# An attention stage on five engines: nine transposes per pair, subtraction on GpSimd, value copies on VectorE, sums last

### What is the reference?

```python
scores = jnp.einsum('bqhd,bkhd->bhqk', q, k) / math.sqrt(float(DH))
mask = jnp.tril(jnp.ones((S, S), dtype=scores.dtype))
scores = scores * mask
scores = jnp.where(scores == 0, -jnp.inf, scores)
attn = jax.nn.softmax(scores, axis=-1)
out = jnp.einsum('bhqk,bkhd->bqhd', attn, v).reshape(B, S, D)
return out @ W_o.T
```

### What was edited?

The probabilities get a new layout with gaps that are cleared once: the 69 keys of a late slot and the 24 keys of an early one stand together in 120 columns, and the two 48-key slots of a pair of halves in 112. One transpose then turns both, so that there are nine instead of eighteen per pair, in three groups; ScalarE still makes six copies of them. GpSimd subtracts the maximum, besides scaling. VectorE copies the values out of PSUM instead of ScalarE, after the maxima, and its sums and reciprocal of the older pair come at the end of its step. The exponential becomes three instructions, the second masking pass four. The transposes now use fixed banks: groups 0 and 1 bank 0, group 2 and the product with V bank 1.

```diff
+LONG, MIDDLE = 3 * P // 4 + KEYS[0], P // 2
+SPREAD = 2 * 3 * (LONG + MIDDLE)
...
-    GROUPS = [(o, k) for o in range(2) for k in range(3)]
+    TURNS = [[(0, 2, 0), (0, 0, 3 * P // 4)], [(1, 2, 0), (1, 0, 3 * P // 4)], [(0, 1, 0), (1, 1, MIDDLE)]]
...
-        probs = [*(env["store"][:, n * 2 * WIDTH:(n + 1) * 2 * WIDTH].rearrange("p (o c) -> p o c", o=2) for n in range(2)),
-                 sb(ctx, "probs2", [P, 2, WIDTH])[:, :, :]]
+        probs = [env["store"][:, 0:SPREAD], *(sb(ctx, f"probs{n}", [P, SPREAD])[:, :] for n in (1, 2))]
         p_t = [env["W12"][0][0:S, E * 2 * HID - (n + 1) * TURNED:E * 2 * HID - n * TURNED] for n in range(2)]
-        row_max = sb(ctx, "row_max", [P, 2, SLOTS])
+        row_max = [sb(ctx, f"row_max{n}", [P, 2, SLOTS]) for n in range(2)]
...
+        def longs(tile):
+
+            return tile[:, 0:6 * LONG].rearrange("p (o j c) -> p o j c", o=2, j=3)
+
+        def middles(tile):
+
+            return tile[:, 6 * LONG:SPREAD].rearrange("p (j o c) -> p o j c", o=2, j=3)
+
+        def spread_out(tile, k):
+
+            if k == 1:
+                return middles(tile)[:, :, :, 0:KEYS[1]]
+            return longs(tile)[:, :, :, 0:S] if k == 2 else longs(tile)[:, :, :, LONG - KEYS[0]:LONG]
...
-        def turned_bank(s, r):
-
-            return ring[(7 * s + (r + 1 if r else 0)) % 2]
-
-        def sums_bank(s):
-
-            return ring[(7 * s + 1) % 2][:, 0:4 * SLOTS * ROWS].rearrange("p (i u q) -> p i u q", i=2, u=DK)
+        def turned_bank(r):
+
+            return ring[(0, 0, 1)[r]]
+
+        sums = ring[1][:, 0:4 * SLOTS * ROWS].rearrange("p (i u q) -> p i u q", i=2, u=DK)
...
+            for n in range(3):
+
+                pool.memset(longs(probs[n])[:, :, :, S:LONG - KEYS[0]], 0.0).then_inc(gaps_cleared, 1)
+                pool.memset(middles(probs[n])[:, :, :, KEYS[1]:MIDDLE], 0.0).then_inc(gaps_cleared, 1)
             pool.wait_ge(pt_cleared, 2)
+            pool.wait_ge(gaps_cleared, 6)
 
             def body(s, active):
+                if active(1):
+                    m = s - 1
+                    pool.wait_ge(max_done, m + 1)
+                    for k in range(3):
+                        last = pool.tensor_tensor(spread_out(probs[m % 3], k), spread_out(probs[m % 3], k),
+                                                  over_keys(row_max[m % 2], k), ALU.subtract)
+                    last.then_inc(shifted, 1)
                 if active(2):
                     m = s - 2
                     pool.wait_ge(inv_done, m + 1)
                     for k in range(3):
-                        last = pool.tensor_tensor(by_slot(probs[m % 3], k), by_slot(probs[m % 3], k),
+                        last = pool.tensor_tensor(spread_out(probs[m % 3], k), spread_out(probs[m % 3], k),
                                                   over_keys(inv_sum[m % 2], k), ALU.mult)
                     last.then_inc(probs_ready, 1)
...
                 def copy_turned(r):
-                    m, (o, k) = s - 3, GROUPS[r]
-                    act.wait_ge(pt_done, 6 * m + r + 1)
+                    m = s - 3
+                    act.wait_ge(pt_done, 3 * m + r + 1)
                     if r == 0:
                         after(act, o_done, m - 1)
                         if m == 0:
                             act.wait_ge(pt_cleared, 2)
-                    at = (o * SLOTS + 3 * k) * P
-                    act.activation(p_t[m % 2][0:KEYS[k], at:at + 3 * P], turned_bank(s, r)[0:KEYS[k], 0:3 * P],
-                                   ACT.Copy).then_inc(pt_copied, 1)
+                    for o, k, first in TURNS[r]:
+                        at = (o * SLOTS + 3 * k) * P
+                        last = act.activation(p_t[m % 2][0:KEYS[k], at:at + 3 * P],
+                                              turned_bank(r)[first:first + KEYS[k], 0:3 * P], ACT.Copy)
+                    last.then_inc(pt_copied, 1)
 
                 if active(0):
                     copy_projected(0)
                 if active(2):
                     m = s - 2
                     act.wait_ge(shifted, m + 1)
-                    act.activation(probs[m % 3], probs[m % 3], ACT.Exp, scale=float(DH) ** -0.5).then_inc(exp_done, 1)
+                    for k in range(3):
+                        last = act.activation(spread_out(probs[m % 3], k), spread_out(probs[m % 3], k), ACT.Exp,
+                                              scale=float(DH) ** -0.5)
+                    last.then_inc(exp_done, 1)
...
                     m = s - 3
                     copy_turned(1)
-                    act.wait_ge(v_done, m + 1)
-                    after(act, o_done, m - 1)
-                    for i in range(2):
-                        last = act.activation(
-                            v_sb[2 * (m % 2) + i][:, :, 0:4:3, :].rearrange("p (k g) i d -> p k g i d", k=2),
-                            ps_v[:, i, :, :].rearrange("p k (g i d) -> p k g i d", i=2, d=DH), ACT.Copy)
-                    last.then_inc(v_copied, 1)
-                    for r in range(2, 6):
-                        copy_turned(r)
+                    copy_turned(2)
...
                 def turn(r):
-                    m, (o, k) = s - 3, GROUPS[r]
+                    m = s - 3
                     if r == 0:
                         pe.wait_ge(probs_ready, m + 1)
-                        after(pe, pt_copied, 6 * m - 1)
-                    elif r == 2:
+                        pe.wait_ge(gaps_cleared, 6)
+                        after(pe, pt_copied, 3 * m - 1)
+                    elif r == 1:
+                        pe.wait_ge(pt_copied, 3 * m + 1)
+                    else:
+                        after(pe, pt_copied, 3 * m)
                         after(pe, o_copied, m)
-                    else:
-                        pe.wait_ge(pt_copied, 6 * m + max(r - 1, 1))
                     for j in range(3):
-                        at = OFFSETS[k] + j * KEYS[k]
-                        mm = pe.transpose(turned_bank(s, r)[0:KEYS[k], j * P:(j + 1) * P],
-                                          probs[m % 3][:, o, at:at + KEYS[k]], ident[:, :])
+                        at, width = (6 * LONG + 2 * j * MIDDLE, MIDDLE + KEYS[1]) if r == 2 else ((3 * r + j) * LONG, LONG)
+                        mm = pe.transpose(turned_bank(r)[0:width, j * P:(j + 1) * P],
+                                          probs[m % 3][:, at:at + width], ident[:, :])
                     mm.then_inc(pt_done, 1)
...
                     pe.wait_ge(v_copied, m + 1)
-                    pe.wait_ge(pt_copied, 6 * m + 6)
+                    pe.wait_ge(pt_copied, 3 * m + 3)
...
                     turn(1)
                     values()
-                    for r in range(2, 6):
-                        turn(r)
+                    turn(2)
...
+                if active(1):
+                    dve.wait_ge(zero_marked, m + 1)
+
+                    after(dve, pt_done, (m - 2) * 3)
+                    for k, which in ((0, slice(0, 2)), (2, slice(0, 2)), (1, 0), (1, 1)):
+                        last = dve.scalar_tensor_tensor(spread_out(x, k)[:, which], by_slot(masked, k)[:, which], MASKED,
+                                                        by_slot(ps_s[m % 2], k)[:, which], ALU.mult, ALU.add)
+                    last.then_inc(masked_done, 1)
+                if active(1):
+                    dve.wait_ge(masked_done, m + 1)
+                    after(dve, shifted, m - 1)
+                    for k in range(3):
+                        last = dve.tensor_reduce(row_max[m % 2][:, :, 3 * k:3 * k + 3], spread_out(x, k), AX.X, ALU.max)
+                    last.then_inc(max_done, 1)
+                if active(3):
+                    m = s - 3
+                    dve.wait_ge(v_done, m + 1)
+                    after(dve, o_done, m - 1)
+                    for i in range(2):
+                        last = dve.tensor_copy(
+                            v_sb[2 * (m % 2) + i][:, :, 0:4:3, :].rearrange("p (k g) i d -> p k g i d", k=2),
+                            ps_v[:, i, :, :].rearrange("p k (g i d) -> p k g i d", i=2, d=DH))
+                    last.then_inc(v_copied, 1)
                 if active(2):
                     e, y = s - 2, probs[(s - 2) % 3]
                     dve.wait_ge(exp_done, e + 1)
                     for k in range(3):
-                        last = dve.tensor_reduce(row_sum[:, :, 3 * k:3 * k + 3], by_slot(y, k), AX.X, ALU.add)
+                        last = dve.tensor_reduce(row_sum[:, :, 3 * k:3 * k + 3], spread_out(y, k), AX.X, ALU.add)
                     last.then_inc(sum_done, 1)
-                if active(1):
-                    dve.wait_ge(zero_marked, m + 1)
-
-                    after(dve, pt_done, (m - 2) * 6)
-                    dve.scalar_tensor_tensor(x, masked[:, :, :], MASKED, ps_s[m % 2][:, :, 0:WIDTH], ALU.mult,
-                                             ALU.add).then_inc(masked_done, 1)
-                if active(2):
```

(14 more changed lines are left out.)

### What does the profiler show before the change?

How to read it: one execution, slowest core, us unless ns; L and a number is a source line. 1 busy time by engine, 2 the same in 40 slices (tenths; PEclk the granted TensorE clock), 3 DMA queues, 4 the chain that set the end, 5 groups by cost and what they waited for, 6 DMA issues and landing times.

```text
span 868.3 us, 26794 instructions
## 1 busy us (share of the span) xinstructions
PE 817.6 (94%) x9851; PEld 714.4 (82%) x9852; DVE 433.0 (50%) x1332; ACT 508.1 (59%) x1302; POOL 404.8 (47%) x465
## 2 busy tenths in 40 slices
PE   6999989999999998987989999999999999999994
PEld 5999767777777775746989999999999999999994
DVE  3565588788888885787912222222222222222221
ACT  2565468888888887461955555555555555555550
POOL 2343322222222222440056666666666666666653
PEclk9999999999999999998999999999999999999997
DMA  9430103121100000468013333233223323333332
GB/s 313 131 115 13 49 3 113 34 65 35 41 11 17 16 3 3 161 223 336 29 44 51 51 50 49 49 49 49 49 43 49 48 46 48 48 49 49 49 45 25
DMA packets 44088, 57.53 MB, mean 66 GB/s; under 512 B 7744, under 2 KB 37056, under 8 KB 44000
## 3 DMA queue, kind: packets, MB, share of 16 engines
q0 software_dynamic: 17024, 20.25, 14.9%
q1 hardware_dynamic: 24224, 33.70, 11.8%
q10 hardware_dynamic: 2752, 2.37, 0.9%
HBM read 34.60 MB, written 19.41 MB: 62 GB/s over the span
## 4 chain that ended last, share of the span: by engine, by line
PE 51%; DVE 2%; DMA 1%; issue 0%; POOL 0%; POOLq 0%; DVEq 0%
PE ps_h L1366 31%; PE ps_y L1375 15%; PE ps_xt_moe L1356 2%; PE ps_h L1340 1%; PE ps_y L170 1%; DMA out<-y_sb,dest 0%; DMA x_in<-normed_rows,source_i 0%; DVE at_row L1211 0%; POOL out L1126 0%; DVE running L1178 0%; DVE work L1192 0%; DVE slot_f L1193 0%; DVE dense L1219 0%; DVE in_tile L1208 0%; DVE tile_expert L1216 0%
## 5 line engine op out<-in xcount | busy, mean ns | idle before, releaser
L1366 PE MATMUL ps_h<-x_t,w_tile 128*128 128x128 f32 x2432 | 284.0, 275 | 0.0
L1366 PEld LDWEIGHTS ps_h<-x_t,w_tile 128*128 128x128 f32 x2432 | 277.6, 192 | 0.1
L1258 DVE TENSOR_TENSOR hidden_t<-gated,ps_h 128x512 f32<-128x512 f32 x76 | 52.1, 686 | 247.0 <-PE ps_h L1366 247.0
L1302 ACT ACTIVATE w_tile<-W 128x1024 f32 x152 | 152.4, 1049 | 25.6 <-issue 25.5
L1375 PE MATMUL ps_y<-W,hidden_t 128*128 x608 | 143.7, 379 | 0.0
L1126 POOL DMA_INDIRECT out<-y_sb,dest x76 | 123.3, 1622 | 31.1 <-issue 24.2
L1296 ACT ACTIVATE x_t<-ps_xt_moe 128x256 f32<-128x256 f32 x76 | 29.1, 383 | 173.3 <-PE ps_xt_moe L1356 173.3
L1112 POOL DMA_INDIRECT prob_in<-prob_rows,prob_at x76 | 76.9, 1012 | 92.6 <-DVE weight L1267 83.4
L1375 PEld LDWEIGHTS ps_y<-W,hidden_t 128*128 128x128 f32 x608 | 109.8, 190 | 11.8
L610 POOL TENSOR_TENSOR store<-store,inv_sum 128x144 f32<-128x144 f32 (+2 forms) x66 | 44.2, 698 | 120.0 <-DVE inv_sum L823 120.0
L641 ACT ACTIVATE W<-ring 24x384 f32<-24x384 f32 (+2 forms) x192 | 86.1, 481 | 8.9 <-PE ring L736 8.4
(11 more groups left out here) (176 smaller groups left out, 1379.8 us busy)
## 6 DMA issues: line engine op xcount, KB each, us to landing
W<-w SPq DMA_DIRECT2D x24, 512.0 KB, 5.7
W<-patches SPq DMA_DIRECT2D x19, 384.0 KB, 6.4
out<-store SPq DMA_DIRECT2D x35, 128.0 KB, 1.8
normed_rows<-store SPq DMA_DIRECT2D x35, 128.0 KB, 1.7
c_swap<-c_t SPq DMA_DIRECT2D x32, 69.8 KB, 2.1
rows<-txt ACTq DMA_DIRECT2D x3, 512.0 KB, 19.4
prob_in<-prob_rows,prob_at POOLq DMA_INDIRECT x76, 2.4
out<-y_sb,dest POOLq DMA_INDIRECT x76, 3.8
```

The costliest lines, as they stand in the source:

```text
L1258: dve.tensor_tensor(hidden_t[1 - par][:, :, :].rearrange("p c t -> p (c t)"), gated[:, :], ps_h[1 - par][:, 1, :], ALU.mult).then_inc(hidd ...
L1302: last = act.activation(w_tile[par][:, k, :], W12[k][:, bass.ds(expert * (2 * HID), 2 * HID)], ACT.Copy)
L1366: mm = pe.matmul(ps_h[1 - par][:, half, c * P:(c + 1) * P], w_tile[1 - par][:, k, half * HID + c * P:half * HID + (c + 1) * P], x_t[1 - pa ...
```

### How long did it take before?

| what | before |
|---|---|
| median of 3 runs | 871.18 us (870.76 to 873.78) |
| profiled execution, its own time | 870.1 us |
| profiled execution, span of the trace | 868.3 us |
| TensorE (PE) busy, whole span | 817.6 us, 94% |
| ScalarE (ACT) busy | 508.1 us, 59% |
| VectorE (DVE) busy | 433.0 us, 50% |
| GpSimd (POOL) busy | 404.8 us, 47% |
| granted TensorE clock, mean | 0.987 |

### What was expected?

A chain within one attention step, from first transposes to GpSimd's scaling, was taken as the bound: 7.73 against 7.21 us, 0.52 us over some 31 steps gives 16 us, gap clearing perhaps 1 more, 888 us in all (877 to 903).

### What happened to the run time?

Change in run time: +5.8%.

| what | after |
|---|---|
| median of 4 runs | 919.79 us (919.13 to 926.17) |
| ratio to the kernel before (871.67 us beside it) | 1.0576, 95% interval 1.0546 to 1.0607 |
| profiled execution, span of the trace | 917.4 us |
| TensorE (PE) busy, whole span | 840.1 us, 92% |
| ScalarE (ACT) busy | 506.6 us, 55% |

TensorE has fewer instructions and yet more busy time. The page of the kernel after shows why, in its 40 slices of the span: the last line is the granted clock in tenths.

What follows compares the result with a forecast made beforehand.

Steps and rivals of the forecast that it cites:

- the loop: Attention step: first transposes through values, value copies, sums, reciprocal and scaling to the next transposes, 7.73 us against 7.21 us.
- this term: Attention steps: 0.52 us more per step over some 31 steps gives 16 us.
- TensorE's wait: Attention step: TensorE will sit idle before its first transposes; no size or further cost was given.
- by busy time alone: Attention step after the change: counting only the engines' work, it would drop to roughly 6.5 us.
- nearly whole: Attention step before the change: TensorE and ScalarE were said to fill its 7.21 us almost completely.
- the strongest rival: Follow-up with value copies on ScalarE: nine fewer transposes drop the clock, 885 us or more; no chance given.
- The forecast's upper range: Attention on VectorE: GpSimd's subtraction may hold up the value copies, pushing the time upwards; range to 903 us.
- the way to a faster kernel: TensorE ends the values 0.6 us sooner, loop about 7.1 us, time 865 us; chance of faster 0.09.

### Why was the prediction wrong: the loop was right, the clock was left out?

The kernel became slower, as was forecast, but at 919.8 us instead of 888 (877 to 903).

**Right: a loop sets the step.** The forecast was that sums behind the value copies close a loop, from the first transposes over the values, their copies on VectorE, the sums, the reciprocal and GpSimd's scaling to the next step's transposes, of 7.73 us against a step of 7.21 us. Its links add up to the measured step: 3.42 us on TensorE from the first transposes to the end of the values, 0.75 for the copies, 1.14 sums, 0.27 reciprocal, 1.90 scaling, and some 0.14 of hand-overs less overlaps make 7.62 us. With the clock held up by two useless products per step, the step stayed at 7.62 us and the 31 steps between the first and the last scaling took 14.9 us more than before; the forecast for this term was 16 us. That the two are so close is partly luck: a step grew by 0.41 us, not by the 0.52 us of the forecast, which over 31 steps gives 12.7 us, and the rest arises where the pipeline fills and drains. With the value copies alone moved back to ScalarE the sums no longer waited, the step fell to 7.03 us, and the kernel took 870.25 us, as long as before.

**Wrong: TensorE's wait was taken to cost its own length only.** The forecast said that TensorE would sit idle before its first transposes, and gave that no further price. It also reckoned with less idle time than there was: by busy time alone it put a step at roughly 6.5 us, but the work of TensorE was about 5.9 us (7.62 less waits of 1.37 and 0.38). ScalarE, too, did not fill the old step nearly whole, as the forecast had it: it had been busy for 167.2 of 200 us. In the changed kernel TensorE stood still for 1.32 to 1.37 us there in each step at full clock, and also about 0.4 us ahead of projections, which need the value copies' bank. In several stretches of attention the granted clock then went from 1.00 to 0.50, that is from 2.4 to 1.2 GHz; one of them lasted from about 168 to 219 us, another only from about 281 to 287 us. At half clock TensorE was the limit itself and a step took 10.4 us instead of 7.62. This is the main cause of the measured outcome: two products per step that compute nothing, put into that wait, held the clock at 1.00 from 130 to 330 us, where its mean had been 0.77, and the time went from 919.8 to 889.85 us. So the falls of the clock that this wait brings cost 29.9 of the 48 us, and the loop most of the rest.

The trace of the kernel after shows what came ahead of the fall at 168 us, here in stretches of 2 us (length, then busy time of TensorE; granted clock third from the right):

```profile
164.00:166.00 2.00, 0.97 (x64) 0.83 (x57) 1.24 (x3) 1.62 (x7) 1.61 (x3) 1.00 0.61 139
166.00:168.00 2.00, 1.66 (x43) 1.35 (x47) 1.93 (x8) 1.04 (x3) 0.29 (x1) 1.00 0.47 163
168.00:170.00 2.00, 2.00 (x52) 1.46 (x43) 0.53 (x2) 1.43 (x8) 1.39 (x3) 0.56 0.00 0
170.00:172.00 2.00, 1.92 (x13) 1.21 (x13) 1.06 (x4) 1.10 (x3) 0.51 (x1) 0.50 0.00 0
```

TensorE had stood idle for 1.37 us up to 166.34, and by 170 the clock was at half; it came back only after some 50 us in which TensorE had hardly a gap (busy for 50.70 of the 51 us from 168 to 219). The Trainium skill, in "TensorE: Matmul & The Clock Gate", section "A second HAM failure mode: psum-queue depth-cycling", tells of a kernel in which short and frequent idles of TensorE between groups of products make the clock swing between its two levels. The trace agrees: the waits here are 1.4 us and less, and the clock swings.

An equal wait was not followed by a fall every time. Between 219 and 280 us the kernel after waited eight times before its first transposes, for 1.32 to 1.38 us each; after the first seven waits the clock stayed at 1.00, and after the eighth, which ended at 278.91, it was at 0.50 from 281 us on. What decides whether a wait is followed by a fall stays open.

```profile
219.00:280.00 61.00, 46.98 (x1352) 36.89 (x1348) 44.23 (x114) 47.65 (x161) 30.42 (x48) 1.00 0.11 30
278.91 0.54 PE L759 MATMUL ring<-ident,probs 128*120 128x128 f32 x3 [1.32 <-POOL probs L635]
281.00:283.00 2.00, 2.00 (x30) 1.46 (x19) 0.14 (x1) 1.48 (x7) 1.78 (x3) 0.50 0.04 8
```

**Not the cause by itself: nine transposes fewer.** Less work per step leaves TensorE more room to idle, so this was the strongest rival. With the value copies back on ScalarE the nine transposes stayed away, TensorE waited 0.75 us before its first transposes in every other step and 1.1 us per step all in all (against 1.75 us in the changed kernel), and the clock was 1.00 from 130 to 330 us. With the old eighteen transposes and the new order on VectorE, steps were even longer (7.92 us on average) and the clock stayed at 0.99 in that stretch; the kernel took 899.97 us. There the chain ran from the scores over two steps, so it is not the same loop, but TensorE waited up to 1.1 us for the scaled probabilities too. Only the kernel with both the loop and the nine transposes lost the clock for long in its steady steps. No run separates the length of the single wait from the idle time of a whole step, and which idle time is just enough to lose the clock stays open.

**Not the cause: GpSimd's second pass.** The forecast's upper range allowed for GpSimd's subtraction holding up VectorE's copies. Two copies take 0.75 us where the subtraction runs beside them (it ends at 237.40 in the step that was read, and the copies run from 236.66 to 237.41) and 0.74 to 0.75 us with the old transposes, where the subtraction is on VectorE. The step of 7.03 us also has both GpSimd passes in it.

**Not seen: the way to a faster kernel.** The forecast named one, TensorE reaching the end of the values 0.6 us sooner with fewer waits. It didn't come: that part of the loop was 3.42 us, not less than the 3.35 read before.

### What carries over to other kernels?

When work moves to another engine, follow one buffer through a full round of the pipeline and add up the links: here the sum of durations gave the new step within 0.11 us, although TensorE, ScalarE and VectorE had less work per step. Then ask what the engine whose clock can fall does in the wait that is left. An idle microsecond per step on TensorE was worth 30 us over the stage because the clock fell with it; two useless products in the gap, which left the step at 7.62 us, told which part of the loss was the chain's and which the clock's. The gap has to hold them: four took longer than the wait and made the step 8.00 us.

### What did the runs show of the hardware?

At half clock the step grew by a factor of 1.36 only (10.4 against 7.62 us), because TensorE had been waiting for a part of the shorter step. Its own work between waits, about 5.9 us at full clock (7.62 less 1.37 and 0.38 of waits), filled the whole 10.4 us.

A subtraction on VectorE with two operands in SBUF took longer beside GpSimd's pass: before the change its 288-element piece took 1138 ns, more than the 577 ns of the 414-element one, and it began while GpSimd scaled (VectorE's subtraction starts at 211.01, GpSimd's pass lasts from 210.05 to 212.06). With the sums moved to the end and the subtraction left on VectorE, GpSimd's pass fell elsewhere and the same piece took 453 ns. The two pieces before the change, then the one of 288 elements with the late sums:

```profile
L831 DVE TENSOR_TENSOR store<-store,row_max 128x288 f32<-128x288 f32 x19 | 21.6, 1138 | 0.0
...
L831 DVE TENSOR_TENSOR store<-store,row_max 128x414 f32<-128x414 f32 x19 | 11.0, 577 | 0.0
...
L814 DVE TENSOR_TENSOR store<-store,row_max 128x288 f32<-128x288 f32 x15 | 6.8, 453 | 0.0
```

The Trainium skill, "GPSIMD Engine Reference", section "1. Specifications", has GpSimd share its way into SBUF with VectorE, with contention for instructions of two SBUF inputs; these rows agree. Not every piece was slowed: the first one, of 144 elements, also began inside the pass and took 309 ns in both kernels. No run moved GpSimd's pass alone, so the cause is likely and not shown.
